# A decoder layer on one core: first weights loaded in two parts, and work reordered around the second call's normalisation

## The diff under test

The layer norm's first part of three batches is cut in two (one batch, then two). The first K and V weights arrive in two transfers each, the first two of the four contraction blocks ahead of batch 1. Statistics, casts and the turn of batch 1 are reordered to match. At the cross attention's start the variances of batches 0 to 11 are taken as 4 and then 8; ScalarE casts the first query slots ahead of two copies, and casts batch 2's key and query slots in VectorE's place; the logits of batch 1 come ahead of the turn of batch 0's maxima. In the last stage's last pass squares and final additions come one step sooner.

```diff
--- before.py
+++ after.py
@@ -183,11 +183,11 @@
     ln_ps = q_ps[:, :, :].rearrange("p h (k t) -> p h k t", k=KT)
     num_heads = num_ps[:, 0:HG * AUG].rearrange("p (h e) -> p h e", h=HG)
 
-    ln = LayerNorm(sb, sem, "ln_", x, stats, h_cols, ident, minus_half, normed, (0, 1, 4, 8, 12))
+    ln = LayerNorm(sb, sem, "ln_", x, stats, h_cols, ident, minus_half, normed, (0, 1, 2, 4, 8, 12))
 
     x_in = [sem(f"x_in{i}") for i in range(len(ln.parts))]
     bias_in, raw_in = sem("bias_in"), sem("raw_in")
-    first_q_in, first_kv_in, first_o_in = sem("first_q_in"), sem("first_kv_in"), sem("first_o_in")
+    first_q_in, first_kv_in, first_o_in = sem("first_q_in"), [sem(f"first_kv_in{i}") for i in range(2)], sem("first_o_in")
     first_hi, first_lo = sem("first_hi"), sem("first_lo")
     ones_set, zeros_set = sem("ones_set"), sem("zeros_set")
     hi_split, weights_ready = sem("hi_split"), sem("weights_ready")
@@ -228,15 +228,22 @@
             sp.dma_start(wo_raw[:, :, :], Wo.rearrange("(g j p) n -> g p j n", j=PAIRS, p=P)
                          [bass.ds(g, 1)].rearrange("g p j n -> (g p) j n")).then_inc(arrived, 16)
 
+        def load_first_kv(i):
+            at = slice(2 * i, 2 * i + 2)
+            for a, W in enumerate((Wk, Wv)):
+                sp.dma_start(wkv_raw[:, at, a, :], W.rearrange("(k p) n -> p k n", p=P)[:, at, 0:GW])\
+                    .then_inc(first_kv_in[i], 16)
+
         load_x(0)
+        load_first_kv(0)
         load_x(1)
-        load_w(wkv_raw[:, :, 0, :], Wk, 0, first_kv_in)
-        load_w(wkv_raw[:, :, 1, :], Wv, 0, first_kv_in)
+        load_first_kv(1)
+        load_x(2)
         load_w(wq_raw[:, :, :], Wq, 0, first_q_in)
-        load_x(2)
+        load_x(3)
         load_o(0, first_o_in)
-        load_x(3)
         load_x(4)
+        load_x(5)
         sp.dma_start(bias[:, :], bo.rearrange("(a d) -> a d", a=1).to_broadcast([P, D])).then_inc(bias_in, 16)
         attention.load_positions(sp)
         with sp.Fori(1, GROUPS) as g:
@@ -261,13 +268,13 @@
                 pool.wait_ge(ln.norm_done, b + 1)
                 pool.tensor_tensor(x[:, b, :], x[:, b, :], bias[:, :], ALU.add).then_inc(bias_added, 1)
 
-        for i in range(3):
+        for i in range(4):
             ln.pool(pool, i)
         pool.wait_ge(bias_in, 16)
         add_bias(0)
-        ln.pool(pool, 3)
+        ln.pool(pool, 4)
         add_bias(4)
-        ln.pool(pool, 4)
+        ln.pool(pool, 5)
         add_bias(8)
 
         def split_group(g, gg):
@@ -295,10 +302,11 @@
             raw, high, _ = first_parts[n]
             act.activation(high, raw, ACT.Copy).then_inc(first_hi, 1)
 
+        act.wait_ge(first_kv_in[0], 32)
+        first_high(0)
         ln.high(act, 0, ln_ps)
-        act.wait_ge(first_kv_in, 32)
-        first_high(0)
         ln.normalise(act, 1)
+        act.wait_ge(first_kv_in[1], 32)
         first_high(1)
         ln.high(act, 1, ln_ps)
         ln.normalise(act, 2)
@@ -377,8 +385,7 @@
     @block.tensor
     def _(pe):
         start(pe, q_done, kv_done, kvm_done, num_done, o_turned, y_done)
-        for b in range(2):
-            ln.turn(pe, b, ln_ps)
+        ln.turn(pe, 0, ln_ps)
 
         def project_q(it, s):
             w, blk, tok = wq[s // NB], it * (STEPS // 4) + s // 4, s % NB * P
@@ -396,6 +403,7 @@
                 pe.wait_ge(first_lo, 1)
             for k in range(KT):
                 if first and k == 2:
+                    ln.turn(pe, 1, ln_ps)
                     pe.wait_ge(weights_ready, done(0))
                 mm = matmul_split(pe, kv_ps[:, s % 2, :], [h_cols[i][:, k, tok:tok + P] for i in range(2)],
                                   [w[i][:, k, :] for i in range(2)], k == 0, k == KT - 1)
@@ -520,16 +528,18 @@
         measure(0)
         ln.normalise_first(dve)
         measure(1)
+        first_low(0, first_lo)
+        ln.factors(dve, 1)
         ln.low(dve, 0, ln_ps)
-        ln.factors(dve, 1)
-        first_low(0, first_lo)
+        measure(2)
         first_low(1, weights_ready)
+        ln.factors(dve, 2)
         ln.low(dve, 1, ln_ps)
         first_low(2, weights_ready)
         ln.low(dve, 2, ln_ps)
-        measure(2)
+        measure(3)
         ln.low(dve, 3, ln_ps)
-        ln.factors(dve, 2)
+        ln.factors(dve, 3)
         dve.wait_ge(zeros_set, 2)
 
         def place_kv(n, p):
@@ -581,9 +591,9 @@
                 if turns:
                     ln.low(dve, turns[-1], ln_ps)
                 if s in (3, 6):
-                    measure(s // 3 + 2)
+                    measure(s // 3 + 3)
                 if s in (4, 7):
-                    ln.factors(dve, s // 3 + 2)
+                    ln.factors(dve, s // 3 + 3)
 
         def steps(it, first):
             n0 = it * STEPS
@@ -605,10 +615,10 @@
             steps(it, False)
         place_kv(TOTAL - 1, 1)
         divide(TOTAL - 2, 0)
+        attention.variances(dve, 0)
         low_o(TOTAL - 3, 1)
         attention.ctx_low(dve, 0, 0)
         add_y(TOTAL - 4, NB - 4)
-        attention.variances(dve, 0)
         divide(TOTAL - 1, 1)
         low_o(TOTAL - 2, 0)
         attention.normalise(dve, 0)
@@ -619,6 +629,7 @@
         add_y(TOTAL - 2, NB - 2)
         attention.ctx_low(dve, 1, 1)
         attention.normalise(dve, 1)
+        attention.variances(dve, 1)
         dve.wait_ge(attention.slots_set, 6)
         attention.fill_slots(dve, "k", 0, 0)
         attention.rotate_first_q(dve)
@@ -1193,8 +1204,8 @@
     def normalise(self, dve, m):
         at = slice(m, m + 1) if isinstance(m, int) else bass.ds(m, 1)
         row = self.x[:, at, :].rearrange("p b d -> p (b d)")
-        early = isinstance(m, int) and m < 5
-        dve.wait_ge(self.rstd_done, 1 if early else 2)
+        part = sum(m >= first for first in self.BATCHES[:2]) if isinstance(m, int) and m < 5 else 3
+        dve.wait_ge(self.rstd_done, part)
         dve.wait_ge(self.x_turned, done(m - 1))
         dve.tensor_scalar(self.normed[:, :], row, self.mean_var[:, at, 0:1].rearrange("p b e -> p (b e)"),
                           self.rstd[:, at], ALU.subtract, ALU.mult).then_inc(self.normed_done, 1)
@@ -1325,7 +1336,7 @@
 
         if second:
             self.measure_last(dve, self.NB - 1, self.NB)
-            self.variances(dve, 1)
+            self.variances(dve, 2)
         if project and not second:
             self.copy_tables(dve, l)
         if turn:
@@ -1465,6 +1476,7 @@
                 pool.memset(k_slots[:, :, 3 * HD + 2:self.SLOT].bitcast(F32), 0.0).then_inc(self.slots_set, 1)
             invert(0)
             self.rotate(pool, "k", 0)
+            invert(1)
             self.rotate(pool, "k", 1)
             pool.wait_ge(self.linear_y_added, linear_over)
             pool.memset(self.max_turn[:, 2 * H:].bitcast(F32), 0.0).then_inc(self.const_set, 1)
@@ -1480,7 +1492,7 @@
                 self.rotate(pool, which, 3)
             for l in range(4):
                 self.add_bias(pool, l)
-            invert(1)
+            invert(2)
             with pool.Fori(2, NB // 2) as i:
                 for p in range(2):
                     self.pool_step(pool, i * 2 + p)
@@ -1567,8 +1579,8 @@
         self.turn_second_q(pe, 0)
         self.project_q(pe, 2, range(6, 12))
         pe.wait_ge(self.const_set, self.CONSTS)
+        self.logits(pe, 1, 1, 0)
         self.turn_max(pe, 0, True)
-        self.logits(pe, 1, 1, 0)
         self.project_v(pe, 1, 1, 0, True)
         self.turn_second_q(pe, 1)
         self.project_v(pe, 1, 1, 1, True)
@@ -1586,9 +1598,9 @@
         self.weigh_values(pe, 0, 0, 0)
 
     def scalar_head(self, act):
+        self.slots_high(act, "q", 0, 0)
         for j in range(2):
             self.copy_k_cols(act, 0, 0, j)
-        self.slots_high(act, "q", 0, 0)
         self.x_high(act, 1)
         self.copy_v(act, 0, 0)
         for j in range(2, 4):
@@ -1612,12 +1624,14 @@
         self.copy_q_cols(act, 1, 1, 0)
         self.copy_q(act, 2)
         self.copy_max(act, 0)
+        self.slots_high(act, "k", 2, 0)
         self.copy_q_cols(act, 1, 1, 1)
         self.copy_v(act, 1, 1)
         self.copy_q_cols(act, 1, 1, 2)
         self.ctx_high(act, 3, 1)
         self.x_high(act, 3)
         self.exponential(act, 0, 0)
+        self.slots_high(act, "q", 2, 0)
         self.copy_q_cols(act, 1, 1, 3)
         self.copy_k(act, 3)
         self.exponential(act, 0, 1)
@@ -1639,12 +1653,12 @@
         dve.wait_ge(self.const_set, self.CONSTS)
         self.split_max(dve, 0)
         self.maxima(dve, 1, 0)
-        self.fill_slots(dve, "k", 2, 0)
+        self.fill_slots(dve, "k", 2, 0, "scalar")
         self.maxima(dve, 1, 1)
         self.ctx_low(dve, 3, 1)
         self.x_low(dve, 3)
         self.maxima(dve, 1, 2)
-        self.fill_slots(dve, "q", 2, 0)
+        self.fill_slots(dve, "q", 2, 0, "scalar")
 
     def tensor_tail(self, pe, ffn):
 
@@ -1862,7 +1876,7 @@
         ffn.add_group(dve, 1, 7)
         ffn.code(dve, 5)
 
-    BATCHES, MEASURED = (0, 12, 16), 36
```

(24 more changed lines are left out.)

## The program it belongs to

```python
x = x + linear_attention(layernorm(x), Wq, Wk, Wv, Wo, bo)     # 32 heads of 64, 2 sequences folded into 16 batches
x = x + cross_attention(layernorm(x), ctx, pos, pos, Wq, Wkv, Wout, bout)   # 32 heads of 16
x = x + rms(ffn(layernorm(x), gate_up_fp4, down_fp4))          # hidden 1408, weights unpacked from 4 bits

def linear_attention(h):      # per batch and head
    q, k, v = relu(h @ Wq), relu(h @ Wk), h @ Wv
    kv = k.T @ v
    return (q @ kv) / clip(q @ k.sum(0), 1e-6) @ Wo + bo

def cross_attention(h, ctx):  # per batch and head
    q, k = rope(h @ Wq, pos), rope(ctx @ Wk, pos)
    return softmax(q @ k.T / 4) @ (ctx @ Wv) @ Wout + bout
```

## The kernel as it stood

| what | value |
|---|---|
| median of 3 runs | 1525.67 us (1524.93 to 1525.72) |
| the profiled execution's own time | 1526.38 us |
| its span in the profile | 1523.0 us |
| TensorE busy (PE) | 1497.8 us, 98% |
| VectorE busy (DVE) | 846.7 us, 56% |
| ScalarE busy (ACT) | 575.6 us, 38% |
| GpSimd busy (POOL) | 490.1 us, 32% |
| chain that ended last | PE 97%, DVE 1%, DMA 1%, ACT 1% |

### Its profile

One profiled execution on the slowest core, in us unless ns is written; L12 is line 12 of the kernel. 1 busy time (PEld: TensorE's weight loads), 2 busy tenths in 40 slices (PEclk: granted clock), 3 DMA queues, 4 the chain that ended last, 5 costly groups with the idle time before them and its releaser, 6 DMA issues.

```text
span 1523.0 us, 25710 instructions
## 1 busy us (share of the span) xinstructions
PE 1497.8 (98%) x9310; PEld 1241.2 (81%) x9310; DVE 846.7 (56%) x1803; ACT 575.6 (38%) x1103; POOL 490.1 (32%) x330
## 2 busy tenths in 40 slices
PE   6999999999999999999999999999999999999998
PEld 5888888888888888888888877888888777887886
DVE  5633333334443333533334577777776898676767
ACT  4331212122121112212111256666666776544453
POOL 2441303104004004013031166444445446464533
PEclk9999999999999999999999999999999999999999
DMA  5110100100001001001000100000000000000001
GB/s 173 56 56 1 56 1 1 56 0 23 34 2 56 0 1 56 0 2 63 1 1 1 39 12 7 10 9 9 8 5 10 15 13 1 1 11 18 28 1 56
DMA packets 35326, 33.99 MB, mean 22 GB/s; under 512 B 12163, under 2 KB 27538, under 8 KB 35222
## 3 DMA queue, kind: packets, MB, share of 16 engines
q1 hardware_dynamic: 35222, 32.60, 6.6%
HBM read 27.87 MB, written 4.19 MB: 21 GB/s over the span
## 4 chain that ended last, share of the span: by engine, by line
PE 97%; DVE 1%; DMA 1%; issue 1%; ACT 1%; POOL 0%; SPq 0%; ACTq 0%; DVEq 0%
PE c_ps_g L2265 11%; PE a_kv_ps L50 8%; PE c_ps_y L2281 8%; PE a_kv_ps L52 8%; PE a_kv_ps L51 8%; PE b_ps_x L822 6%; PE a_q_ps L50 4%; PE a_q_ps L52 4%; PE a_q_ps L51 4%; PE a_last_ps L50 4%; PE a_last_ps L52 4%; PE a_last_ps L51 4%; PE a_kvm_ps L408 4%; PE a_num_ps L417 4%; PE b_ps_s L879 3%; PE b_ps_t L918 2%
## 5 line engine op out<-in xcount | busy, mean ns | idle before, releaser
L540 DVE COPY a_kv_diag<-a_kvm_ps 64x130 f32<-64x130 f32 x256 | 74.3, 290 | 451.9 <-PE a_kvm_ps L408 450.1
L2364 DVE SCALAR_TENSOR_TENSOR c_acc<-c_ps_g,c_gu_s,c_acc 128x512 f32<-128x512 f32 x264 | 191.1, 749 | 63.5 <-ACT c_acc L2334 34.2
L314 ACT ACTIVATE a_k_rows<-a_kv_ps 128x256 f32<-128x256 f32 x128 | 49.1, 384 | 398.4 <-PE a_kv_ps L52 398.4
L277 POOL TENSOR_TENSOR a_odd<-raw,ones 128x1024 fp32r<-128x1024 f32 (+1 forms) x12 | 29.2, 2464 | 270.4 <-PE a_last_ps L52 270.4
L563 DVE TENSOR_TENSOR x<-x,a_last_ps 128x512 f32<-128x512 f32 x128 | 88.0, 687 | 32.4 <-PE a_last_ps L52 32.0
L329 ACT ACTIVATE a_q_cols<-a_q_ps 128x512 f32<-128x512 f32 x64 | 38.1, 597 | 177.6 <-PE a_q_ps L52 177.6
L50 PE MATMUL a_kv_ps<-even,a_h_colsh 128*128 128x512 f32 x256 | 102.9, 402 | 0.0
L52 PE MATMUL a_kv_ps<-even,a_h_colsl 128*128 128x512 f32 x256 | 101.2, 395 | 0.0
L51 PE MATMUL a_kv_ps<-even,a_h_colsh 128*128 128x512 f32 x256 | 100.8, 394 | 0.0
L50 PE MATMUL a_kv_ps<-a_odd,a_h_colsh 128*128 128x512 f32 x256 | 100.1, 391 | 0.0
L52 PE MATMUL a_kv_ps<-a_odd,a_h_colsl 128*128 128x512 f32 x256 | 99.8, 390 | 0.0
(11 more groups left out here) (404 smaller groups left out, 3946.4 us busy)
## 6 DMA issues: line engine op xcount, KB each, us to landing
raw<-in_L_attn_Wk SPq DMA_DIRECT2D x8, 512.0 KB, 5.1
raw<-in_L_attn_Wv SPq DMA_DIRECT2D x8, 512.0 KB, 6.3
raw<-in_L_attn_Wq SPq DMA_DIRECT2D x8, 512.0 KB, 3.7
raw<-in_L_attn_Wo SPq DMA_DIRECT2D x8, 512.0 KB, 7.1
x<-in_x SPq DMA_DIRECT2D x3, 1024.0 KB, 11.2
out_x<-x SPq DMA_DIRECT2D x3, 1024.0 KB, 4.3
normed<-in_ctx SPq DMA_DIRECT2D x16, 128.0 KB, 2.0
raw<-in_L_xattn_Wq SPq DMA_DIRECT2D x1, 1024.0 KB, 5.3
```

Of the source, the lines that this page charges most:

```text
L540: ins = dve.tensor_copy(kv_diag[p][at, :, AUG * e:AUG * (e + 1)], kvm_ps[at, 0:PAIRS * 2 * AUG].rearrange("p (j e) -> p j e", j=PAIRS) [:, ...
L2364: dve.scalar_tensor_tensor(acc, self.psum("group", n, q), self.gu_s[:, a, n % self.C, k:k + 1], acc, ALU.mult, ALU.add).then_inc(self.summ ...
```

## On the chip

The edit hardly moved the run time (-0.34%).

The changed kernel took 1520.44 us (median of 6 runs, 1519.63 to 1522.18) against 1525.64 us for the kernel before (6 runs beside them): ratio 0.9966, 95% interval 0.9954 to 0.9977, so 5.2 us faster.

A forecast was written before the change was run, and what follows sets the result against it. TensorE, busy 1497.8 of 1523.0 us, was taken as the bound, so only closing its gaps helps. Terms 1.5 + 0.2 + 0.6 + 2.4 = 4.7 us, shaded to 4.4, gave 1521.3 us, range 1519.2 to 1524.2.

The forecast's parts named there:

- The main cause: Second batch's logits: casting slots on ScalarE closes TensorE's 1.50 us wait and its slow products; 2.4 of 2.8 us counted.
- the term for the start: Kernel start: with half the weights leading, the first projection is released at 10.6 us, not 12.14; gain about 1.5 us.
- The clock: Behind the row maxima wait: about 3 us of slow products return a further 1.3 us if the clock stays up.
- Into the cross attention: Before the cross attention: the 0.8 us normalised row wait goes, a delayed output addition costs about 0.6; net 0.2 us.
- The query slots' wait: Cross attention's start: TensorE's 0.6 us wait for the query slots goes, as ScalarE casts them first.
- The tail: Last stage: squares and additions move off steps where TensorE waits for nothing; gain 0.

## Afterwards

### Why the prediction was right in total, and wrong at the start

The forecast was 4.4 us faster, to 1521.3 us within 1519.2 to 1524.2; 5.2 us and 1520.44 us were measured. The main cause and its mechanism were right; the term for the start was too large by far, and most of the others were somewhat small.

**The main cause: VectorE's casts of the third batch's slots had held TensorE idle for 1.50 us, and the idle time had halved its clock for 3.4 us behind it.** With these casts on ScalarE as the only part of the change, the kernel took 1521.91 us against 1525.29 us, and the stretch of TensorE's work around them went from 6.14 to 3.02 us. In the full change it went to 3.32 us, 2.82 of the 5.2 us between the traces. The prediction counted 2.4 there, 2.8 less a deduction because the load added to ScalarE would delay an exponential. No such delay came: the two exponentials start 0.70 us behind their logits in both kernels. What the stretch had to give was 3.1 us, and 0.3 us of the wait is left in the full change.

**The clock.** The prediction read products of 0.63 us behind the wait as the lower level and put 1.3 us on it. The trace has a granted clock of 0.50 (1.2 GHz) from 907.9 to 911.3 us, and the changed kernel's has 1.00 (2.4 GHz) there and on to the last product. With the old wait left in place but filled with five unused products, the clock stayed at 1.00 and the stretch was 1.44 us shorter: about half of the main term is clock, half is wait. The Trainium skill, "TensorE: Matmul & The Clock Gate", Part 1, says that the half-rate clock is the default state and that activity releases it; the run with the fill agrees. The fall does not look the same in every execution of the kernel before. Of 47 timed beside the experiments, the eight with a mean granted clock of 1.000 took 1522.5 to 1523.9 us, and the six with 0.995 took 1527.8 to 1529.3 us, around a median of 1525.3 us. None of the 63 executions of the changed kernel and of the six kernels of the experiments had a mean below 0.998. Only one execution of the kernel before has a trace, so where the clock fell in the others is not shown.

**A second part closes most of the same wait.** The prediction did not count the exchange on TensorE that puts the second batch's logits ahead of the turned maxima. Alone it cut the stretch to 3.80 us, because VectorE's cast then started 0.17 us ahead of a GpSimd pass and took 0.76 instead of 1.59 us. But 2.1 us came back behind the stretch, where VectorE's pass for the query slots stood 2.73 us beside GpSimd and TensorE waited again, so the kernel with the exchange alone took 1523.64 us against 1525.28 us. The parts are not additive either: the casts on ScalarE alone are worth 3.4 us, but taking only them out of the full change costs 1.9 us (1522.36 us). Between the two traces, 0.44 us of this is in the stretch and 1.3 us behind it, in two new waits of TensorE for VectorE, of 0.77 and 0.65 us. The Trainium skill, "SBUF — State Buffer", section "SBUF: two separate sides", says that VectorE, when it uses both its ports or reads two inputs from SBUF, and GpSimd take a shared port pair as an exclusive lock, and whichever starts first keeps it for its whole instruction. The pairs of durations agree: 1.59 and 1.28 us with GpSimd first, 0.76 and 1.73 us with VectorE first.

**The start: the term that was mis-sized.** The prediction had the first projection begin at 10.6 us instead of TensorE's resuming at 12.14, a gain of 1.5 us. It began at 11.73 us: 0.4 us. Two steps of the estimate failed. The data of batch 1, taken to be there at 7.3 us, now travel behind half of K and V. VectorE waited for them until 8.24 us, and until 8.37 to 8.60 us in the three other kernels with the new start:

```profile
6.12 0.56 POOL L95 TENSOR_TENSOR a_ln_rstd<-a_ln_var_eps,minus_half 128x1 f32<-128x1 f32 x1 [2.92 <-DVE a_ln_var_eps L90]
...
8.24 0.69 DVE L83 BATCH_NORM_STATS2 stats<-x 128x6 f32<-128x512 f32 x1 [0.98 <-DMA x<-in_x]
...
9.26 1.22 DVE L526 TENSOR_TENSOR even<-raw,even 128x1024 fp32r<-128x1024 f32 x1
9.42 1.46 POOL L95 TENSOR_TENSOR a_ln_rstd<-a_ln_var_eps,minus_half 128x1 f32<-128x1 f32 x1 [2.74 <-DVE a_ln_var_eps L90]
10.92 0.16 DVE L102 SCALAR_TENSOR_TENSOR a_ln_shift<-a_ln_mean_var,a_ln_rstd 128x1 f32<-128x1 f32 x1 [0.45 <-POOL a_ln_rstd L95]
10.99 0.69 DVE L132 TENSOR_TENSOR a_h_colsl<-a_q_ps,a_h_colsh 128x512 fp32r<-128x512 f32 x1
...
11.73 0.80 PE L50 MATMUL a_kv_ps<-even,a_h_colsh 128*128 128x512 f32 x1 [3.30 <-DVE a_h_colsl L132]
```

In these rows of the changed kernel GpSimd's power of one column takes 1.46 us beside VectorE's weight split, where the same power for batch 0 takes 0.56 us alone, and VectorE's next instruction, put ahead of the one that TensorE needs, waits 0.45 us for it. And of the 0.4 us nothing certain is left at the first Q projection. The slow first products last until anywhere from 15.1 to 18.1 us in eight traces, and the first Q projection starts at 24.38 us on average in the four with the old start (23.61 to 25.28) and at 24.28 us in the four with the new (23.82 to 24.57). The 0.68 us between the two traces compared here is mostly this scatter. Whether the new start is worth nothing, 0.1 or 0.4 us stays open. From the first Q projection to the last K by V product took 841.80 us before and 841.54 us after; the means of the four traces each are 841.84 and 841.60 us, and their ranges overlap, so this 0.26 us stays open too. The Trainium skill, "TensorE: Matmul & The Clock Gate", Part 1, calls the number of slow products at a kernel's start run-variable; the traces agree, with five to twelve projection products begun at the slow pace.

**Into the cross attention.** Predicted 0.2 us net: a wait of 0.8 closed, 0.6 lost since the variances delay an output addition that TensorE awaits. The loss was read rightly. From the last K by V product to the product behind that addition took 4.37 us before and 4.87 us after, 0.50 lost; from there to the first turn of x it took 3.87 us and 2.85 us, 1.02 won; net 0.52. All four traces with this part have 7.71 or 7.72 us over the two together, all four without it 8.24. The query slots' wait, predicted 0.6 us, gave 0.39.

**The tail.** Predicted 0. From the second transposed logits to the end took 611.55 us before and 611.23 us after. The kernel with the casts on ScalarE alone has 611.61, the full change with batch 0's low half ahead of batch 1's shift 611.25, so the 0.32 us is likely real. Among the waits the one for a transfer of the maxima at 1204 us, 0.4 us before, is gone. All four traces without the rest of the change have it, those with the casts alone or the exchange alone among them, and none of the four with it has; which line took it away was not tried.

**Why the total was close: luck in part.** The sum was 4.7 us and the traces differ by 5.2. The start gave 0.8 us less than counted even in these two traces, and 1.4 us less by the means. The stretches behind the linear attention gave 1.1 us more: 0.4 in the main one, 0.3 into the cross attention, 0.2 by the exchange and 0.3 in the tail, less 0.2 for the query slots. The linear attention's 0.26 us, if real, adds to these. So misses of opposite sign cancelled, and the measured 5.2 us has itself an interval of 3.5 to 7.0 us.

### What to carry to other kernels

Where TensorE is 98% busy, look for its few waits and read the pace of the products behind each: here closing a wait of 1.5 us gave 3.1 us, since the clock had fallen with it, and filling a wait with unused products shows how much of the cost is clock. A pass that takes twice its usual time next to a GpSimd pass is a matter of who starts first; moving it to ScalarE takes that pass out of the contest (the cast took 1.05 us there), while reordering only wins it this time, and can lose it at the next pass. What stays on VectorE stays in the contest: its subtraction for the key slots took 1.75 us beside GpSimd in the changed kernel. Two traces are too few to judge a gain at a kernel's start when the slow products there end at a different time in each run.

### What the runs showed of the hardware

- An idle time of 1.50 us was enough to bring the granted clock from 1.00 to 0.50 at 907.9 us, for 3.4 us; the same idle time filled with five products was not, and neither was one of 0.60 us in the same place (granted clock 1.00 throughout, in two kernels). Eight of 47 executions of the kernel before had a mean granted clock of 1.000, so the fall does not come in full each time.
- At the start, products took 0.63 us and followed each other at 0.43 us, as at half clock, while the granted clock of the profile read 1.00 (12.1 to 13.2 us in the kernel before). The trace's record of the clock begins only at 17.0 us in that kernel, and at 15.1 to 18.1 us in the eight traces, each time where the slow products end: the 1.00 ahead of it is the absence of a record.
- VectorE's slot cast took 0.75 or 1.59 us by whether it began 0.16 us ahead of a GpSimd pass or 0.25 us behind its beginning, and GpSimd's pass 1.73 or 1.28 us.
